# One of 25 gathered neighbour rows per tile made by TensorE instead of GpSimd, in a two-layer graph kernel

### Which function is being tuned?

```python
# layer 0
h = maximum(layernorm(x), 0)
idx = top_k(where(adj != 0, -arange(N), -inf), 25)     # first 25 neighbours of each node
agg = max over the 25 picks of h[idx]                  # -inf where there is none; at least 0 if degree <= 25
x = x + relu(concat([h, agg]) @ W0 + b0)
# layer 1
h = maximum(layernorm(x), 0)
wh = h @ W1
e = leaky_relu(wh @ a1 + (wh @ a2).T, 0.2), -9e15 where adj == 0
x = x + softmax(e) @ wh
```

### Which lines change?

GpSimd gathers 24 rows per tile. The 25th row is made on the other engines. Once per graph, SyncE loads the graph's whole table (2048 rows, 2 MB) into SBUF (`gather_h`). In each step PE transposes the 25th key, spread over 128 columns, into PSUM. DVE compares it with the 16 x 128 source row numbers in one instruction of 128 x 2048 (`one_hot`). PE multiplies the 16 one-hot matrices with the 16 parts of the table, adding up in PSUM. ACT copies the product into the 25th place of `rows`, where DVE reads it in the next step. The two PSUM results lie in `z_ps`, the buffer of the attention scores, so PE waits for the score's last reader first. A node without a 25th neighbour gets a row of zeros, as from the table's zero row.

```diff
+GATHERED = PICKS - 1
     # the phase tables get "g" (make the 25th row) and "l" (load the table of the next graph)
+        gather_h = sb("gather_h", [P, TILES_PER_GRAPH, CH])
+        source_key = sb("source_key", [P, TILES_PER_GRAPH])
+        one_hot = sb("one_hot", [P, TILES_PER_GRAPH, P])
+        pick_ps, row_ps = z_ps[:, 0:P], z_ps[:, 512:512 + CH]
     # SyncE, ahead of the step's other transfers
+                if "l" in stages:
+                    graph = k // TILES_PER_GRAPH
+                    for stored in h_stored:
+                        hold(sp, stored, (graph + 1) * (TILES_PER_GRAPH // 2 * 16))
+                    if at(k, 1):
+                        table_rows = first_table[0:NODES, :]
+                    else:
+                        hold(sp, row_ps_made, k - 1)
+                        table_rows = table[bass.ds(graph % TABLE_GRAPHS * TABLE_ROWS, NODES), :]
+                    sp.dma_start(gather_h[:], table_rows.rearrange("(t p) c -> p t c", p=P)).then_inc(gather_h_loaded, 16)
     # GpSimd
-                    for i in range(PICKS):
+                    for i in range(GATHERED):
                         pool.indirect_dma_start(
     # VectorE
                 def last_maximum():
+                    dve.wait_ge(row_copied, upd + 1)
                     after(written[1])
...
+                def make_one_hot():
+                    wide = [P, TILES_PER_GRAPH, P]
+                    hold(dve, pick_ps_made, k)
+                    dve.tensor_tensor(one_hot[:], pick_ps.unsqueeze(1).broadcast_to(wide),
+                                      source_key[:].unsqueeze(2).broadcast_to(wide),
+                                      ALU.is_equal).then_inc(one_hot_made, 1)
...
-                    dve.wait_ge(rows_loaded[slot], in_slot(upd, slot) * (PICKS * 16))
+                    dve.wait_ge(rows_loaded[slot], in_slot(upd, slot) * (GATHERED * 16))
...
                     grouped = group_round(3)
+                if "g" in stages:
+                    make_one_hot()
     # ScalarE, between the activation that makes h2 and the copy of its transpose
+                if "g" in stages:
+                    hold(act, row_ps_made, k)
+                    act.activation(rows[:, 1 - slot, GATHERED * CH:PICKS * CH], row_ps, ACT.Copy).then_inc(row_copied, 1)
     # TensorE, score()
-                    if "t" not in stages:
+                    if "t" in stages:
+                        pe.wait_ge(row_copied, TILES)
+                    else:
+                        pe.wait_ge(row_copied, k if "c" in stages else k - 1)
                         pe.wait_ge(mask_made, att + 1)
     # TensorE, after the transposes of h and agg (update_ps), before the products of y
+                if "g" in stages:
+                    pe.wait_ge(picks_made, k)
+                    if "a" in stages:
+                        wait(pe, leaky_made, att if "c" in stages else att + 1)
+                    pe.transpose(pick_ps, top_keys[:, GATHERED:PICKS].broadcast_to([P, P]), ident[:]).then_inc(pick_ps_made, 1)
     # TensorE, after the products of y, before the transposes of h2
+                if "g" in stages:
+                    pe.wait_ge(one_hot_made, k)
+                    pe.wait_ge(gather_h_loaded, ((k - 1) // TILES_PER_GRAPH + 1) * 16)
+                    for node_tile in range(TILES_PER_GRAPH):
+                        last = pe.matmul(row_ps, one_hot[:, node_tile, :], gather_h[:, node_tile, :],
+                                         start=node_tile == 0, stop=node_tile == TILES_PER_GRAPH - 1)
+                    last.then_inc(row_ps_made, 1)
```

More of the change, by code:

```diff
@@ L66 @@
 PHASES = [
[L67 to L72, removed]
+    (0, 2, "nbpf", "nbpfgl"),
+    (2, 4, "nbpfguh", "nbpfguhs"),
+    (4, 16, "nbpfguhs", "nbpfguhs"),
+    (16, 18, "nbpguhs", "nbpguhsol"),
+    (18, 20, "nbpgusoca", "nbpgusoam"),
+    (20, 32, "nbpgusoamr", "nbpgusoamr"),
+    (32, 34, "nbpgusoamr", "nbpgusoamrl"),
 ]
@@ L76 @@
 GRAPH_PHASES = [
-    (0, 2, "nbpusocamr", "nbpusoamr"),
-    (2, 16, "nbpusoamr", "nbpusoamr"),
+    (0, 2, "nbpgusocamr", "nbpgusoamr"),
+    (2, 14, "nbpgusoamr", "nbpgusoamr"),
+    (14, 16, "nbpgusoamr", "nbpgusoamrl"),
 ]
 LAST_PHASES = [
[L82 to L88, removed]
+    (98, 100, "nbpgusocamr", "nbpgusoamr"),
+    (100, 110, "nbpgusoamr", "nbpgusoamr"),
+    (110, 112, "bpgusoamr", "bpgusoamr"),
+    (112, 114, "bpgusoamr", "bpgusoamrl"),
+    (114, 116, "bpgusocamr", "bpgusoamr"),
+    (116, 126, "bpgusoamr", "bpgusoamr"),
+    (126, 128, "bpgusoamr", "pgusoamr"),
+    (128, 130, "gusoamr", "usoamre"),
     (130, 132, "socamret", "oamret"),
@@ L247, in graph_layers @@
         table_base_i = adj_att[:, GROUPS:GROUPS + 9]
+        source_key_i = adj_att[:, 512:512 + TILES_PER_GRAPH]
         update_ps = ps("update_ps", [P, 512])
@@ L271, in graph_layers @@
         vals_made, picks_made = sem("vals_made"), sem("picks_made")
+        gather_h_loaded, pick_ps_made = sem("gather_h_loaded"), sem("pick_ps_made")
+        one_hot_made, row_ps_made, row_copied = sem("one_hot_made"), sem("row_ps_made"), sem("row_copied")
         agg_made, ha_ps_made, ha_t_made, y_made = sem("agg_made"), sem("ha_ps_made"), sem("ha_t_made"), sem("y_made")
@@ L347, in step, with step_and_table @@
                     second_transfers()
-            run_steps(sp, step)
+            def step_and_table(k, slot, stages):
+                if "l" in stages:
[8 more added lines that the diff above has]
+                    sp.dma_start(gather_h[:], table_rows.rearrange("(t p) c -> p t c", p=P)).then_inc(gather_h_loaded, 16)
+                step(k, slot, stages)
+            run_steps(sp, step_and_table)
             for stored in (*h_stored, *x1_stored, *result_stored):
@@ L363, in _ @@
                       channel_multiplier=0).then_inc(pool_made, 1)
+            pool.iota(source_key_i, [[-P, TILES_PER_GRAPH]], base=NODES, channel_multiplier=-1).then_inc(pool_made, 1)
             pool.iota(group_off[:], [[0, TOP], [1, GROUP]], base=0, channel_multiplier=0).then_inc(pool_made, 1)
@@ L366, in _ @@
                 pool.memset(group_bits[:, :, o:o + 1], 1 << (GROUP - 1 - o)).then_inc(pool_made, 1)
-            pool.wait_ge(pool_made, 14)
+            pool.wait_ge(pool_made, 15)
             pool.affine_select(out=ident[:], in_=ident_zero, compare_op=ALU.not_equal, fill=1.0, base=0,
@@ L374, in _ @@
                                    pattern=[[-GROUP, P // GROUP]], channel_multiplier=1).then_inc(pool_made, 1)
-                pool.wait_ge(pool_made, 16 + o)
+                pool.wait_ge(pool_made, 17 + o)
             pool.memset(zeros, 0.0).then_inc(zeros_made, 1)
             pool.memset(parts_sum[:], 0.0).then_inc(pool_made, 1)
-            pool.wait_ge(pool_made, 24)
+            pool.wait_ge(pool_made, 25)
             for row in PART_ROWS:
@@ L448, in _ @@
             done(last)
-            dve.wait_ge(pool_made, 23)
+            dve.wait_ge(pool_made, 24)
             dve.tensor_copy(group_base[:], group_base_i).then_inc(dve_consts_made, 1)
             dve.tensor_copy(table_base[:], table_base_i).then_inc(dve_consts_made, 1)
+            dve.tensor_copy(source_key[:], source_key_i).then_inc(dve_consts_made, 1)
             dve.tensor_copy(ident_b[:], ident[:]).then_inc(dve_consts_made, 1)
             dve.tensor_scalar(off_scale[:], ident[:], NEG_BIG, None, ALU.mult).then_inc(dve_consts_made, 1)
-            dve.wait_ge(dve_consts_made, 4)
+            dve.wait_ge(dve_consts_made, 5)
             restart()
@@ L479, in weight_constants @@
                                       ALU.mult, ALU.mult).then_inc(dve_consts_made, 1)
-                dve.wait_ge(dve_consts_made, 8)
+                dve.wait_ge(dve_consts_made, 9)
             def step(k, slot, stages):
@@ L728, in step @@
                 if at(k, MASK_LAG):
-                    act.wait_ge(pool_made, 14)
+                    act.wait_ge(pool_made, 15)
                 if at(k, 0):
@@ L798, in step @@
                     act.dma_start(tile_rows(x1_rows, upd), x1[:, slot, :]).then_inc(x1_stored[slot], 16)
+                if "g" in stages:
+                    hold(act, row_ps_made, k)
+                    act.activation(rows[:, 1 - slot, GATHERED * CH:PICKS * CH], row_ps, ACT.Copy).then_inc(row_copied, 1)
+                if "u" in stages:
                     act.wait_ge(h2_ps_made, upd + 1)
@@ L823, in _ @@
         def _(pe):
-            pe.wait_ge(pool_made, 23)
-            pe.wait_ge(dve_consts_made, 4)
+            pe.wait_ge(pool_made, 24)
+            pe.wait_ge(dve_consts_made, 5)
             def transpose_half(tile, half):
@@ L853, in step @@
                     pe.wait_ge(weights_loaded, 64)
-                    pe.wait_ge(dve_consts_made, 9)
+                    pe.wait_ge(dve_consts_made, 10)
                 def transpose_chunk(q):
@@ L889, in step @@
                 if at(k, ATTEND_LAG):
-                    pe.wait_ge(pool_made, 27)
```

(1 more changed line is left out.)

### What did one profiled run look like?

One profiled execution on the slowest core, in us unless ns is written; L12 is line 12 of the kernel. 1 busy time (PEld: TensorE's weight loads), 2 busy tenths in 40 slices (PEclk: granted clock), 3 DMA queues, 4 the chain that ended last, 5 costly groups with the idle time before them and its releaser, 6 DMA issues. The chain is left out here.

```text
span 4286.5 us, 57981 instructions
## 1 busy us (share of the span) xinstructions
PE 2708.0 (63%) x14106; PEld 2010.2 (47%) x14212; DVE 3030.7 (71%) x9943; ACT 1881.8 (44%) x2416; POOL 3044.0 (71%) x3232
## 2 busy tenths in 40 slices
PE   2333356676666666666666676666666766766679
PEld 1222234554544545445445454454454554545467
DVE  6666677777776777767677767777777777777755
ACT  3221234444444445444444444444444444544345
POOL 6777777777777777777777777777777777777700
PEclk9655568787887878878788778887887787878789
DMA  7455656677566776667666675667756676666633
GB/s 243 154 167 153 163 196 206 200 191 202 197 199 195 203 190 212 199 198 200 187 212 190 204 199 186 209 197 203 192 194 206 199 194 184 200 195 193 167 94 105
DMA packets 320567, 811.70 MB, mean 189 GB/s; under 512 B 69475, under 2 KB 184934, under 8 KB 287462
## 3 DMA queue, kind: packets, MB, share of 16 engines
q0 software_dynamic: 153600, 419.64, 37.2%
q1 hardware_dynamic: 114182, 343.20, 22.4%
q10 hardware_dynamic: 52704, 48.00, 3.3%
HBM read 756.02 MB, written 54.53 MB: 189 GB/s over the span
## 5 line engine op out<-in xcount | busy, mean ns | idle before, releaser
L399 POOL DMA_INDIRECT rows<-table,picks x2800 | 2656.0, 949 | 887.5 <-issue 838.7
L868 PE MATMUL att_ps<-wh,prob_t 128*128 128x257 f32 (+1 forms) x4096 | 997.2, 387 | 0.0
L500 DVE TENSOR_TENSOR update_ps<-update_ps,rows 128x256 f32<-128x256 f32 x2816 | 967.5, 426 | 0.0
L868 PEld LDWEIGHTS att_ps<-wh,prob_t 128*128 128x128 f32 x4096 | 755.4, 194 | 90.7
L928 PE MATMUL update_ps<-ident,h 128*128 128x128 f32 x256 | 88.1, 448 | 719.3 <-ACT h L796 719.3
L497 DVE SCALAR_TENSOR_TENSOR update_ps<-update_ps,rows 128x256 f32<-128x256 f32 x256 | 97.8, 428 | 558.4 <-DMA rows<-table,picks 487.2
L399 POOL DMA_INDIRECT rows<-first_table,picks x400 | 379.9, 950 | 143.0 <-issue 140.3
L860 PE MATMUL pt_ps<-ident,e 128*128 128x128 f32 x2048 | 375.3, 314 | 75.7 <-ACT e L755 57.8
L790 ACT ACTIVATE ha_t<-update_ps 128x512 f32<-128x512 f32 x128 | 76.4, 597 | 742.2 <-PE update_ps L920 738.4
L928 PEld LDWEIGHTS update_ps<-ident,h 128*128 128x128 f32 x256 | 37.0, 204 | 778.0 <-ACT h L796 778.0
L762 ACT ACTIVATE prob_t<-pt_ps 128x512 f32<-128x512 f32 x512 | 303.6, 593 | 205.9 <-PE pt_ps L860 205.7
(11 more groups left out here) (94 smaller groups left out, 4133.6 us busy)
## 6 DMA issues: line engine op xcount, KB each, us to landing
adj_pick<-adj SPq DMA_DIRECT2D x128, 1024.0 KB
adj_att<-adj SPq DMA_DIRECT2D x128, 1024.0 KB
rows<-table,picks POOLq DMA_INDIRECT x2800
x_upd<-x SPq DMA_DIRECT2D x128, 128.0 KB, 5.3
x_rows<-x ACTq DMA_DIRECT2D x128, 128.0 KB
x_att<-x_rows SPq DMA_DIRECT2D x128, 128.0 KB, 5.1
out<-result ACTq DMA_DIRECT2D x128, 128.0 KB
h_upd<-table SPq DMA_DIRECT2D x112, 128.0 KB, 5.4
```

Source lines behind the costliest of these rows:

```text
L399: pool.indirect_dma_start(out=rows[:, slot, i * CH:(i + 1) * CH], out_offset=None, in_=first_table if "f" in stages else table, in_offset= ...
L500: written[i % 2] = done(dve.tensor_tensor(half, half, place, ALU.max))
L868: last = pe.matmul(att_ps[:, 0:CH + 1], prob_t[:, q, j, :], wh[:, bass.ds(place, 1), :], start=node_tile == 0, stop=node_tile == TILES_PER ...
```

### What were the times without the change?

| | |
|---|---|
| median of 3 runs | 4288.41 us (4282.93 to 4295.33) |
| the profiled execution's own time, its span | 4288.28 us, 4286.5 us |
| busy POOL, DVE, PE, ACT | 71%, 71%, 63%, 44% |
| mean granted TensorE clock | 0.787 of full speed |
| HBM traffic | 189 GB/s over the span |

### What did the forecast say?

GpSimd's gathers were taken to bound the steady steps; 160 us removed, cut by the two-step loop to 0.8 to 0.9 us in most tiles, 1.25 in the first twenty, less table-load losses: about 105 us saved, 4185 us, between 4115 and 4350.

### Did it help?

Change in run time: -1.1%.

The changed kernel takes 4245.08 us (median of 4 runs, 4239.96 to 4249.12); the kernel before, run beside it, takes 4291.63 us. The ratio is 0.9894, with a 95% interval of 0.9874 to 0.9914: 46.6 us less, about 1.1%. The time lies inside the range that was stated, 4115 to 4350 us, but the saving is less than half of the 105 us that were forecast.

The account below looks back on a forecast made before the run.

Parts of the forecast that it names:

- A little lost where the table is loaded: At the steps that load a graph's table: a small loss, given no size of its own, within about 105 us saved.
- The other terms: Per-tile savings from one gather less: 0.8 to 0.9 us in most steps, 1.25 us in the first twenty without attention.
- GpSimd bounds the steady steps, 1.25 us per gather: GpSimd's gathers: 25 make 31.25 us per tile; one less removes 160 us over 128 tiles if GpSimd stays the bound.
- The one-hot pass costs DVE 2.3 us, the products PE 7.7 us in an idle gap: Added work per tile: DVE's 128x2048 pass, and PE's 16 products in its 5.6 us wait for h2.
- Two periods must hold rows to picks, gathers and landing, so 30.4 us each: Loop of two steps through DVE and GpSimd: 24.6 + 30 + 6.2 us must fit into two periods.
- The strongest way to end slower: PE's list becomes the bound: late products push later work; at a low clock 32.5 us a step, about 4380 us.
- A full 1.25 us in the first twenty tiles: In the first twenty steps, without attention, the whole 1.25 us of the removed gather is saved per tile.

### Why was the prediction wrong?

The forecast was 4185 us, 105 us saved, within 4115 to 4350 us. Measured are 4245.1 us, 46.6 us saved against the kernel run beside it. The direction was right and the time lies in the range; the saving is less than half of the forecast.

- **"A little lost where the table is loaded."** This is the step that failed: a term of the sum that was mis-sized. The other terms (0.8 to 0.9 us on 108 tiles, 1.25 us on 20) make some 117 us, so the sum leaves about 12 us for it, and no row was read for it. Measured, the loss is 61 us: with nothing changed but the order of SyncE's issues, the next tile's neighbour matrix ahead of the wait and the table load, the kernel took 4184.0 us in place of 4245.1. Nothing in the sum asks what stands behind the load in SyncE's list. That 4184.0 is next to the forecast's 4185 is in part luck, as the terms below missed too.
- **GpSimd bounds the steady steps, 1.25 us per gather.** It held. A gather still takes 0.95 us and 0.30 us of issue follow. One gather less, with nothing put in its place, brought 127.6 us of the 160, as GpSimd's waits for picks grew from 48.7 to 87.7 us by themselves.
- **The one-hot pass costs DVE 2.3 us, the products PE 7.7 us in an idle gap.** Measured: 2.29 and 7.17 us. PE's wait for h2's transposes is gone in the steady step, and the granted clock between table loads rose from 0.80 to 0.95; the product behind the gap (128x257, two of them) takes 1.14 us where it took 2.08.
- **Two periods must hold rows to picks, gathers and landing, so 30.4 us each.** The number came out, 30.3 and 30.7 us per tile between table loads for 31.6 before, but by luck: this loop was not the limit. Its landing of 6.2 us rests on a misread row: the gather at 2305.07 us, taken for the first of a tile, is the 24th, and the rows landed 3.6 us after their gathers. After the change it was 3.2 us, and 24.3 + 30 + 3.2 = 57.5 us fit into two periods of 30 us. GpSimd waited for picks only 6.6 us in 420 us there, and a kernel without pass and products has 30.5 us per tile. The strongest way to end slower, PE's list as the bound, did not come.
- **A full 1.25 us in the first twenty tiles.** Too much: the last of the first 16 tiles' gathers starts at 517.7 us where it started at 532.0, 0.89 us per tile.

So the main cause of the small gain is the place of one transfer. In the step that loads the next graph's table, SyncE waits for the last product that reads the old one, puts 2 MB (14.2 us to landing) on its queue, and the neighbour matrix's next tile comes behind both. ScalarE, ready for that tile at 2029.7 us in one such step, got it 15.0 us later; PE, DVE and GpSimd follow in turn. With that transfer behind the wait but ahead of the 2 MB the kernel took 4197.9 us: some 47 us of the loss are the 2 MB ahead of it, some 14 us the late issue. Neither the new passes account for it (with the order turned, the kernel is 16.8 us above one that makes no 25th row at all) nor the bytes themselves, which all these kernels with a table move.

The Trainium skill states, on the page "DMA: Bandwidth & Descriptors", section "Queues, rings and completion order", that SyncE's transfers go through a ring of its own on each DMA engine, whose descriptors are consumed in ring order. The traces agree: the transfer's data was used 17.3 us after its issue when issued behind the 2 MB, and 7.6 us after it when issued ahead of them.

### What carries over to other kernels?

A transfer's price is not its own bytes alone: read which transfers stand behind it in the same engine's list, when each is needed, and how long a wait put ahead of them holds them all. Put a large load with slack behind the smaller one that the next step starts with; here that order was worth more than the change itself, 61 us against 47. When work moves off the bound, look as well at who feeds the bound: with one gather less GpSimd waited 39 us more for picks, before anything was added.

### What did the runs show of the hardware?

Issuing can stall behind a large transfer: the issue of `adj_pick` right behind the 2 MB took SyncE's queue 3.5 to 5.2 us at the seven places (4.71 us at the one shown), where its median is 0.34 us. With the order wait, `adj_pick`, load, it was the issue behind the load, `adj_att`, that took 7.16 us at one place; with `adj_pick` sent a step earlier it took 1.55 us there. And the work added to PE paid for part of itself. Its busy time rose from 2708.0 to 3341.4 us, by 633 us, though the products alone are 947.0 us: its other work took less, at a higher granted clock (0.904 of full speed over the span, 0.787 before). The product behind the former gap shows it most, 408 ns each where it took 675.
